# Routing of the last two attention tiles, slot tables and first bias load rearranged at the turn from attention to experts

## The diff under test

The attention's end is written out for the last two tiles. In tile 30 TensorE does all remaining values and two of the four turns ahead of the previous tile's norm. In tile 31 the routing of tile 30 is set between the values, with `deviation(30)` behind the first of ScalarE's four weight splits. Tile 30 is routed through a second row buffer in the score area. The first expert's weight split moves behind tile 31's on ScalarE, and on GpSimd it is put in two halves, one behind each of the last two scatters. The slot tables are computed in the attention's block, from one more product behind the last `places`, and their block is gone. In the experts' block the first bias load is issued first.

```diff
+    row_b, tables = score[:, 0:ROW], score[:, 512:S]
+    def row_of(n):
+        return row_b if isinstance(n, int) and n == TT - 2 else row
...
# GpSimd
-            for n in range(HC):
-                raw, hi, lo = weight_part(e_parts[0], n)
-                pool.wait_ge(w_hi_ready, n + 1)
-                nc.gpsimd.tensor_tensor(out=lo, in0=raw, in1=hi.bitcast(F32), op=ALU.subtract).then_inc(w_split, 1)
-            for n in (TT - 2, TT - 1):
-                scatter(n)
-                row_again(n)
...
+            scatter(TT - 2)
+            first_slot(range(HC // 2))
+            row_again(TT - 2)
+            scatter(TT - 1)
+            first_slot(range(HC // 2, HC))
+            row_again(TT - 1)
...
# TensorE
+            def tile_without_scores(n, b, prev):
+                first_half(n, b, prev)
+                values(n, CH - 2)
+                values(n, CH - 1)
+                turn(n + 1, 1 - b, 0)
+                turn(n + 1, 1 - b, 1)
+                turn_norm(prev)
+                turn(n + 1, 1 - b, 2)
+                gate_logits(prev)
+                turn(n + 1, 1 - b, 3)
+                places(prev)
+
+            def last_tile(n, b, prev):
+                values(n, 0)
+                turn(n, b, LAG)
+                values(n, 1)
+                turn(n, b, LAG + 1)
+                values(n, 2)
+                turn_norm(prev)
+                turn(n, b, LAG + 2)
+                values(n, 3)
+                gate_logits(prev)
+                turn(n, b, LAG + 3)
+                values(n, LAG)
+                values(n, LAG + 1)
+                places(prev)
+                values(n, LAG + 2)
+                values(n, LAG + 3)
...
             places(TT - 1)
+            pe.wait_ge(hsum_ready, TT + 1)
+            nc.tensor.matmul(PS_K, ones, hsum, start=True, stop=True).then_inc(counted, 1)
# ScalarE
+            def last_tile(n, b, prev):
+                split_weights(n, LAG)
+                deviation(prev)
+                warm_exp()
+                split_weights(n, LAG + 1)
+                copy_norm(prev)
+                split_weights(n, LAG + 2)
+                split_weights(n, LAG + 3)
+                gate_ratio(prev)
...
-            tile(TT - 1, 1, TT - 2, scores_too=False, next_weights=False)
+            tile_without_scores(TT - 2, 0, TT - 3)
+            last_tile(TT - 1, 1, TT - 2)
+            first_slot()
             deviation(TT - 1)
# VectorE
-                dve.wait_ge(row_taken, n + 1)
+                into = row_of(n)
+                if into is row:
+                    dve.wait_ge(row_taken, min(n + 1, TT - 1) if isinstance(n, int) else n + 1)
...
+            normalise(TT - 2, 0)
+            route(TT - 2)
+            place(TT - 2)
+            add_output(TT - 1, 1, 16 * TT // 2)
+            statistics(TT - 1, 1)
             normalise(TT - 1, 1)
             route(TT - 1)
             place(TT - 1)
+            dve.wait_ge(counted, 1)
+            slot_tables(nc, Chain(dve, table_step), tables, cst, PS_K, owner, slot_expert, slot_base)
# the experts' block, SyncE
+            load_b1(slice(0, 1), 0)
             load_x(slice(0, 1), 0)
             e = expert(slice(1, 2))
             load_w1(sp, e, 1)
             load_w2(sp, e, 1)
-            load_b1(slice(0, 1), 0)
```

More of the change, by code:

```diff
@@ L128, in build @@
         attention_1(nc, ctx, ps, big, extra, cst, eps, row, gate, q1_scr, tok_scr, q_parts, k_parts, v_parts, w_parts, wg, bg, x_slots, out,
-                    e_parts, weight_part, load_w1, load_w2, w1_loaded, w2_loaded, w_hi_ready, w_split)
-        slot_tables(nc, ctx, ps, big, cst, gate, owner, slot_expert, slot_base)
+                    e_parts, weight_part, load_w1, load_w2, w1_loaded, w2_loaded, w_hi_ready, w_split, owner, slot_expert, slot_base)
         experts(nc, ctx, ps, big, cst, owner, slot_expert, slot_base, b1, b2, x_slots, out, e_parts, h_parts, x_parts,
@@ L879, in attention_1 @@
 def attention_1(nc, ctx, ps, big, extra, cst, eps, row, gate, q1_scr, tok_scr, q_parts, k_parts, v_parts, w_parts, wg, bg, x_slots, out,
-                e_parts, weight_part, load_w1, load_w2, w1_loaded, w2_loaded, w_hi_ready, w_split):
+                e_parts, weight_part, load_w1, load_w2, w1_loaded, w2_loaded, w_hi_ready, w_split, owner, slot_expert, slot_base):
     ident, ones = cst[:, C_ID:C_ID + P], cst[:, C_ALL:C_ALL + P]
@@ L934, in attention_1 @@
     STATS_STEPS, LN_STEPS, GATE_STEPS, PLACE_STEPS = 1, 2, 7, 5
-    PS_N, PS_G, PS_C = (ps[:, PS_F, a:b] for a, b in ((P, 3 * P), (8, 8 + NE), (16, 16 + NE)))
+    PS_N, PS_G, PS_C, PS_K = (ps[:, PS_F, a:b] for a, b in ((P, 3 * P), (8, 8 + NE), (16, 16 + NE), (24, 24 + NE)))
+    row_b, tables = score[:, 0:ROW], score[:, 512:S]
+    def row_of(n):
+        return row_b if isinstance(n, int) and n == TT - 2 else row
     def sem(n):
@@ L945, in attention_1 @@
     place_step, row_ready, pool_passed, sp_passed = sem("place_step"), sem("row_ready"), sem("pool_passed"), sem("sp_passed")
-    pos_ready = sem("pos_ready")
+    pos_ready, counted, table_step = sem("pos_ready"), sem("counted"), sem("table_step")
     q_loaded = sem("q_loaded")
@@ L1041, in scatter @@
                     pool.indirect_dma_start(out=x_slots, out_offset=bass.IndirectOffsetOnAxis(ap=pos[:, a:a + 1], axis=0),
-                                            in_=row[:, :], in_offset=None).then_inc(row_free, 16)
+                                            in_=row_of(n)[:, :], in_offset=None).then_inc(row_free, 16)
             def row_again(n):
@@ L1066, in _, with first_slot @@
                 tile(TT - 2 + b, more=False, last=TT - 4 + b)
-            for n in range(HC):
-                raw, hi, lo = weight_part(e_parts[0], n)
-                pool.wait_ge(w_hi_ready, n + 1)
-                nc.gpsimd.tensor_tensor(out=lo, in0=raw, in1=hi.bitcast(F32), op=ALU.subtract).then_inc(w_split, 1)
-            for n in (TT - 2, TT - 1):
-                scatter(n)
-                row_again(n)
+            def first_slot(pieces):
+                for n in pieces:
+                    raw, hi, lo = weight_part(e_parts[0], n)
+                    pool.wait_ge(w_hi_ready, n + 1)
+                    nc.gpsimd.tensor_tensor(out=lo, in0=raw, in1=hi.bitcast(F32), op=ALU.subtract).then_inc(w_split, 1)
+            scatter(TT - 2)
[4 more added lines that the diff above has]
+            row_again(TT - 1)
         @block.tensor
@@ L1128, in turn_norm @@
                 for k in range(KC):
-                    last = nc.tensor.transpose(PS_N[:, P * k:P * k + P], row[:, P * k:P * k + P], ident)
+                    last = nc.tensor.transpose(PS_N[:, P * k:P * k + P], row_of(n)[:, P * k:P * k + P], ident)
                 last.then_inc(norm_turned, 1)
@@ L1143, in places, with first_half @@
                 nc.tensor.matmul(PS_C, ones, hsum, start=False, stop=True).then_inc(prefix_ready, 1)
-            def tile(n, b, prev=None, scores_too=True, next_turns=True):
+            def first_half(n, b, prev):
                 for c in range(LAG, CH):
@@ L1151, in tile @@
                 values(n, LAG)
[L1152 to L1155, removed]
+                if prev is not None and (not isinstance(prev, int) or prev > 0):
+                    pe.wait_ge(place_step, prev * PLACE_STEPS + (2 - PLACE_STEPS))
+                count_fails(n + 1, 1 - b)
                 values(n, LAG + 1)
+            def tile(n, b, prev=None):
+                first_half(n, b, prev)
                 for c in range(CH):
-                    if c >= CH - LAG and next_turns:
+                    if c >= CH - LAG:
                         turn(n + 1, 1 - b, c - (CH - LAG))
@@ L1162, in tile @@
                         turn_norm(prev)
-                    if scores_too:
-                        scores(n + 2, c)
-                    if c == 3 and prev is not None and scores_too:
+                    scores(n + 2, c)
+                    if c == 3 and prev is not None:
                         gate_logits(prev)
@@ L1168, in tile @@
                         values(n, LAG + c)
-                    if c == 3 and prev is not None and not scores_too:
-                        gate_logits(prev)
-                    if c == (4 if scores_too else 7) and prev is not None:
+                    if c == 4 and prev is not None:
                         places(prev)
+            def tile_without_scores(n, b, prev):
+                first_half(n, b, prev)
+                values(n, CH - 2)
[23 more added lines that the diff above has]
+                values(n, LAG + 3)
             for c in range(CH):
@@ L1185, in _ @@
                     tile(r * 2 + (b + 2), b, r * 2 + (b + 1))
-            tile(TT - 2, 0, TT - 3, scores_too=False)
-            tile(TT - 1, 1, TT - 2, scores_too=False, next_turns=False)
+            tile_without_scores(TT - 2, 0, TT - 3)
+            last_tile(TT - 1, 1, TT - 2)
             pe.wait_ge(place_step, (TT - 2) * PLACE_STEPS + 2)
@@ L1232, in deviation, with warm_exp, first_half @@
```

(87 more changed lines are left out.)

## The program it belongs to

```python
t = t + _L1_attn_ref(_ln_t(t), Wq, bq, Wk, bk, Wv, bv)      # top 32 of each row of scores, softmax, values
t = t + _L1_ffn_ref(_ln_t(t), Wg, bg, W1, b1, W2, b2)

def _L1_ffn_ref(x, Wg, bg, W1, b1, W2, b2):
    gate_logits = xf @ Wg + bg
    top_w, top_i = jax.lax.top_k(gate_logits, 2)
    top_w = jax.nn.softmax(top_w, axis=-1)
    ...
    for e in range(8):
        h = jax.nn.gelu(xf @ W1[e] + b1[e], approximate=False)
        out = out + w_dense[:, e:e + 1] * (h @ W2[e] + b2[e])
```

## Where the time went without the edit

| | |
|---|---|
| time, median of 3 runs | 2922.34 us (2920.66 to 2924.56) |
| profiled execution, own time | 2923.43 us |
| its span in the profile | 2921.6 us |
| PE / DVE / ACT / POOL busy, share of the span | 91% / 80% / 73% / 33% |
| granted TensorE clock, mean | 0.977 |
| PE busy at 2390:2400, 2400:2410, 2410:2420 us | 1.68, 1.02, 0.56 us of 10 |
| granted TensorE clock there | 0.50 |
| PE busy at 2440:2450 us (experts) | 10.00 of 10 |

### Profiler output for the unedited kernel

One profiled execution on the slowest core, in us unless ns is written; L12 is line 12 of the kernel. 1 busy time (PEld: TensorE's weight loads), 2 busy tenths in 40 slices (PEclk: granted clock), 3 DMA queues, 4 the chain that ended last, 5 costly groups with the idle time before them and its releaser, 6 DMA issues. The chain is left out here.

```text
span 2921.6 us, 70982 instructions
## 1 busy us (share of the span) xinstructions
PE 2667.5 (91%) x24258; PEld 1843.1 (63%) x24258; DVE 2334.0 (80%) x4825; ACT 2139.6 (73%) x3183; POOL 955.2 (33%) x875
## 2 busy tenths in 40 slices
PE   5879999999999999978889999999999958999998
PEld 2343333333333334435578988989889857999998
DVE  6848888888889898866767777777777736999997
ACT  1269999999999999961067767777677745777775
POOL 1300000000000000000034544545445456999997
PEclk9999999999999999989999999999999978999999
DMA  2279101010101010013000000000000016777775
GB/s 108 81 217 324 50 2 31 3 31 2 31 2 31 2 31 2 2 54 117 26 10 25 23 25 23 26 24 22 24 24 26 22 50 200 223 221 220 226 226 130
DMA packets 169351, 212.95 MB, mean 73 GB/s; under 512 B 15872, under 2 KB 153472, under 8 KB 167040
## 3 DMA queue, kind: packets, MB, share of 16 engines
q1 hardware_dynamic: 154560, 190.32, 21.4%
q0 software_dynamic: 14528, 19.40, 3.2%
HBM read 133.49 MB, written 76.19 MB: 72 GB/s over the span
## 5 line engine op out<-in xcount | busy, mean ns | idle before, releaser
L489 ACT ACTIVATE big<-ps,big 128x1024 f32<-128x1024 f32 x1024 | 1052.8, 1163 | 38.9 <-PE ps L588 37.7
L588 PE MATMUL ps<-big 128*32 128x512 f16 x8192 | 571.7, 381 | 40.6 <-DVE big L520 17.3
L601 PE MATMUL ps<-big 128*32 128x512 f32 x4096 | 538.0, 595 | 46.2 <-ACT big L477 45.7
L588 PEld LDWEIGHTS ps<-big 128*32 128x32 f16 x8192 | 234.8, 97 | 527.9 <-issue 328.9
L544 DVE TENSOR_TENSOR big<-big 128x1024 f32<-128x1024 f32 x320 | 396.6, 1239 | 98.9 <-ACT big L489 78.6
L1029 POOL TENSOR_TENSOR w_parts<-extra,w_parts 128x512 fp32r<-128x512 f32 x256 | 328.7, 1289 | 442.0 <-ACT w_parts L1219 439.1
L546 DVE TENSOR_TENSOR big<-big 128x1024 f32<-128x1024 f32 x320 | 396.3, 1238 | 11.0
L453 POOL COPY big<-big 128x512 f32 (+1 forms) x16 | 22.4, 1401 | 1098.6 <-DVE big L527 1098.6
L1621 POOL TENSOR_TENSOR e_parts<-big,e_parts 128x512 fp32r<-128x512 f32 x228 | 306.8, 1827 | 29.7 <-ACT e_parts L1714 29.7
L1203 ACT ACTIVATE big<-ps 128x512 f32<-128x512 f32 x256 | 149.6, 596 | 213.4 <-PE ps L1086 178.4
L1084 PE MATMUL ps<-v_hi,w_parts 128*128 128x256 f32 x1024 | 305.8, 299 | 0.1
(11 more groups left out here) (202 smaller groups left out, 5919.9 us busy)
## 6 DMA issues: line engine op xcount, KB each, us to landing
big<-w_in SPq DMA_DIRECT2D x78, 1024.0 KB, 7.9
x_slots<-big SPq DMA_DIRECT2D x34, 1040.0 KB, 12.2
big<-qk_scr SPq DMA_DIRECT2D x64, 256.0 KB, 6.4
big<-x_slots SPq DMA_DIRECT2D x39, 260.0 KB, 2.8
qk_scr<-big SPq DMA_DIRECT2D x64, 128.0 KB, 1.9
big<-b_in SPq DMA_DIRECT2D x39, 128.0 KB, 8.1
big<-x_in SPq DMA_DIRECT2D x8, 512.0 KB, 8.4
big<-xT_in SPq DMA_DIRECT2D x4, 1024.0 KB, 10.7
```

Of the source, the lines that this page charges most:

```text
L489: nc.scalar.activation(probs[:, g % RING_P, 2 * (u % 2):2 * (u % 2) + 2, :], ps[:, at:at + 2, :], ACT.Exp, bias=bound[hb]).then_inc(exp_do ...
L588: last = nc.tensor.matmul(ps[32 * j:32 * j + 32, at + a, :], kst[hb][:, P * k + 32 * j:P * k + 32 * j + 32], qst[hb][:, 2048 * half + 512 ...
L601: last = nc.tensor.matmul(ps[32 * j:32 * j + 32, PS_O, :], vh[hb][:, 4 * r + j, :], probs[:, g % RING_P, j, :], start=(r == 0), stop=(r == ...
```

## A guess before measuring

A serial chain at the turn from attention to experts was taken to set the time; 15.5 us up to the last row, 2 for the tables and 1.5 for the bias sum to 19, giving 2903 us, range 2896 to 2910.

## Timing with the edit

The edit hardly moved the run time (-0.45%).

| | before | after |
|---|---|---|
| time, median | 2922.34 us (2920.66 to 2924.56) | 2908.51 us (2907.83 to 2910.19) |
| ratio to before, 95% interval | | 0.9955 (0.9943 to 0.9966) |
| profiled execution, own time | 2923.43 us | 2908.21 us |
| its span | 2921.6 us | 2906.4 us |
| VectorE reads tile 31's count of failed rows (ahead of all that the change touches) | 2350.40 us | 2348.66 us |

The kernel is 13.8 us faster; 19 us were forecast. The two profiled executions differ by 15.2 us, but 1.7 of them were there before the changed part began (2350.40 against 2348.66); the marks of the table are counted from that point, and there the change is worth 13.5 us, 13.4 of it won before the first GELU.

The account below looks back on a forecast made before the run.

Parts of the forecast that it names:

- The last pieces: GpSimd's last four weight-split pieces, about 4.9 us, forecast to run beside the slot tables before the block end.
- the turn is a serial chain: Between attention and experts no engine is full; a serial chain sets the time, and savings should reach the kernel's end.
- The routing and the row buffer: Attention's last tiles: filled waits, hidden routing and second buffer make the last row ready 15.5 us sooner, near 2387.
- the 5.14 us that VectorE waited for the row buffer: Last tiles on VectorE: the second buffer takes out this whole wait for the row, 5.14 us.
- TensorE's wait for tile 29's norm: Before the turn, a 4.76 us wait; filled with values and two turns, some 4 us of it comes back.
- tile 30's wait: TensorE's second wait, 2.60 us for tile 30's norm, forecast nearly gone.
- its routing did hide among the values: Tile 30's routing hides among the values, not ahead of tile 31's output, out of GpSimd's eight-piece burst: 4 us.
- its two table loads: Two table loads amid ScalarE's splits, an unsized cost taken off the gain from TensorE's two waits.
- the slowing of VectorE by GpSimd: While the tables run beside GpSimd's scatter and last four pieces, both engines slow each other; within the about 14 us.
- From the last row to the experts' block: Tables beside GpSimd's scatter and pieces, some 5 us of block end behind: about 14 us instead of 16.2, 2 saved.
- The bias first: Start of the experts' block: issuing the bias first removes most of the first GELU's 1.77 us wait, 1.5 us.
- The way to a slower kernel: Routing handoffs stall the values, 21 us return in full, tables end 8 us later: 2930 us; slower chance 0.02.

## Looking back

### Why the prediction was right in direction and too large

The main cause of the gain is that work was taken out of the one-after-another stretch between attention and experts, where TensorE stands nearly idle. With the slot tables moved into the attention's block and the first bias load issued first, and nothing else, the kernel took 2914.56 us against 2922.65 beside it, a ratio of 0.9971 (0.9961 to 0.9982), 7.3 us by the trace; the rest of the change, above all the rearranged routing of the last two tiles, gives the other 6.1 us, as the difference to the whole. That the forecast asked for 19 us and 13.8 came is for the most part due to GpSimd: its pieces of the first expert's weight split hold VectorE's norm of the last tile for 4.5 us, 4.1 more than need be, and this the forecast had not counted. The last pieces, which it had counted, push the block's end back by another 3.3, from the last scatter's landing (2396.4) to their end (2399.7). With the pieces taken off GpSimd (ScalarE wrote plain copies instead) the kernel took 2898.58 us, and both were gone: 7.5 us less by the trace.

Point by point:

- **That the turn is a serial chain, and that its time reaches the kernel's end.** Right. Counted from VectorE's read of tile 31's failed count, which lies ahead of all that the change touches, the first GELU came 13.4 us sooner and the end 13.5.
- **The routing and the row buffer, forecast at 15.5 us up to the last row.** This step failed: it was 9.4 us (52.1 to 42.7), 6.1 short, and two of its terms were mis-sized. The first is the 5.14 us that VectorE waited for the row buffer, booked as gained in full. The wait is gone, but the norm behind it takes 4.50 us instead of 0.41, since the change puts four pieces on GpSimd at the very moment when tile 31's norm is due: 4.1 us. The second is TensorE's wait for tile 29's norm, of which some 4 us were to come back by filling it with products. It was still 3.18 us instead of 4.76, and the product of tile 29's places, now ahead of tile 31's values, waits another 1.52 us for VectorE (2361.22). Two waits of 0.62 and 0.34 us for ScalarE, which stood there before (2364.25, 2365.22), are gone, so 1.0 us came back, 3 short. In part this is GpSimd's doing too: tile 29's norm met a piece of tile 30's weights and took 1.15 us (2355.88) instead of 0.41 (2357.62 before), and a tensor_tensor of its routing took 0.90 us (2359.59) instead of 0.14 (2362.82 before). The other terms came, together about 1 us better than booked: tile 30's wait fell from 2.60 to 0.17, its routing did hide among the values, and while ScalarE made its two table loads TensorE had no wait longer than these 0.17 us. The second buffer had little part in the end of the 5.14 us at tile 31: with one buffer only, VectorE waited 1.09 us for the row at tile 31, and the norm ended 16.8 us behind the start of tile 30's instead of 16.7, in both cases right behind the pieces. That kernel took 2910.25 us, not told apart from 2908.51; since it also frees the row earlier, it doesn't price the buffer for the tiles ahead. The forecast did name the slowing of VectorE by GpSimd, but charged it to the tables alone, where it costs nothing.
- **From the last row to the experts' block, forecast at about 14 us instead of 16.2.** Size right, mechanism wrong. From the last row's end to the start of the experts' block it was 13.9 us, against 16.5 before by the same two marks, but not because 5 us of block end stand behind the tables. The block ends with GpSimd's drain, 5.3 us behind GpSimd's last work, and the tables finish 3.4 us ahead of the drain's end, though one of their steps was held 5.09 us. Put back in a block of their own, the tables left the attention's end where it was and added 5.6 us (2912.82 us for that kernel).
- **The bias first, forecast at 1.5 us.** Right: from the block's start to the first GELU 11.3 us before (2418.9 to 2430.22) and 9.9 after (2405.2 to 2415.09), 1.4 us, and the first GELU no longer waits for the bias.
- **The way to a slower kernel, that the handoffs of the routing stall the values.** It did not come about: with tile 30's norm, logits and places set among tile 31's values, the last output was added 30.3 us after the common mark (2379.00), and 38.4 us before the change (2388.82).

The likeliest time was 5.5 us too low; the range, 2896 to 2910, still holds the time, near its upper end.

What VectorE and GpSimd did to each other is described on a page of the Trainium skill, "SBUF — State Buffer", section "Who interferes with whom": copies and `tensor_scalar` in a two-port mode, and instructions with two SBUF inputs, contend with GpSimd for a shared port pair, and whoever issues first has it for the whole instruction. The traces agree as to which instructions are held, a tensor_scalar and a tensor_tensor with both inputs in SBUF, and show a longer hold: after the change VectorE waited not for one of GpSimd's instructions (about 1.23 us each), but for the whole run of them, 4.50 us, and 9.97 where eight ran. With a wait for the piece before in front of each, the norm took 0.88 us, as the page would have it; in the kernel before a norm got in after 1.08 us without that. The long hold could be seen in the trace of the kernel before: in the experts' block, where runs of GpSimd's pieces follow its indirect DMAs, a VectorE tensor_tensor with both inputs in SBUF took up to 4.31 us (2830.99), with 0.68 as the median.

### What to carry to other kernels

When work is moved to an idle engine, look up which instruction of another engine comes due in that window, not only whether the engine itself is free: a wait that is taken away by a buffer can come back as a longer instruction. Find out which engine lets a block end before counting what stands in front of it; here everything on VectorE up to the end of GpSimd's drain was free, and what GpSimd still did after the last scatter had landed was paid in full. Count gains from a mark that both kernels share, since two profiled executions can differ by more than a microsecond before the change begins.

### What the runs showed of the hardware

- A run of GpSimd tensor_tensor instructions behind an indirect DMA held a VectorE instruction that met it until the whole run was through: 0.41 us became 4.50 with four of them, 0.47 became 5.09 with four and 9.97 with eight. With a wait between GpSimd's instructions the same two took 0.88 and 1.66 us, for 0.6 us more on GpSimd per four pieces. A run of eight in the kernel before, with no indirect DMA right ahead of it, let a norm in after 1.08 us; what makes that difference wasn't tried.
- GpSimd's drain at the end of the attention's block, which ends with two indirect DMAs, takes 5.285 us from the landing of the last one, or 5.3 us from the end of later work; in a block in which GpSimd does nothing it takes 0.047 us. At the end of the experts' block, which also ends with indirect DMAs, it takes 3.97 us. What it waits for in that time was not tried.
